# Four fused graph layers, 32 pairs of graphs: s_j of the last layer from diagonals that GpSimd builds, and another order of the software pipeline

**Trace summary.** One profiled execution on the slowest core, in us unless ns is written; L12 is line 12 of the kernel. 1 busy time (PEld: TensorE's weight loads), 2 busy tenths in 40 slices (PEclk: granted clock), 3 DMA queues, 4 the chain that ended last, 5 costly groups with the idle time before them and its releaser, 6 DMA issues.

```text
span 1108.5 us, 27466 instructions
## 1 busy us (share of the span) xinstructions
PE 1076.6 (97%) x8832; PEld 995.1 (90%) x8832; DVE 946.6 (85%) x3791; ACT 763.8 (69%) x2383; POOL 469.4 (42%) x755
## 2 busy tenths in 40 slices
PE   6899999999999999999999999999999999999994
PEld 5799999999999999999999999999999999999983
DVE  4899988988888988888988888888888888988874
ACT  4567677777677777677777677677677677677672
POOL 4754454344434344434344533444533444343311
PEclk9999999999999999999999999999999999999999
DMA  7120111111111111111111111111101110100001
GB/s 257 63 57 22 36 62 34 49 49 34 35 42 34 49 49 34 38 39 35 47 49 34 43 35 38 45 49 34 47 31 42 40 49 4 33 26 27 16 15 34
DMA packets 53685, 48.59 MB, mean 44 GB/s; under 512 B 13328, under 2 KB 49040, under 8 KB 53648
## 3 DMA queue, kind: packets, MB, share of 16 engines
q1 hardware_dynamic: 53648, 48.14, 14.3%
HBM read 39.73 MB, written 8.39 MB: 43 GB/s over the span
## 4 chain that ended last, share of the span: by engine, by line
PE 93%; DVE 4%; DMA 1%; ACT 1%; issue 1%; POOL 1%; SPq 0%; ACTq 0%; DVEq 0%; POOLq 0%
PE bank L428 23%; PE bank L430 22%; PE bank L429 22%; PE bank L515 6%; PE bank L531 5%; PE bank L522 5%; PE bank L483 4%; PE bank L592 2%; PE bank L697 1%; PE bank L703 1%; DMA vec_in<-in_columns 1%; DVE x L1218 0%; DVE h_m L1155 0%; PE bank L476 0%; DVE work L1278 0%
## 5 line engine op out<-in xcount | busy, mean ns | idle before, releaser
L803 ACT ACTIVATE work<-bank 128x512 f32<-128x512 f32 x256 | 149.7, 600 | 69.0 <-PE bank L522 46.1
L428 PE MATMUL bank<-xT_h_hi,Wqkv_hi 128*128 128x256 f32 x512 | 146.8, 287 | 0.0
L429 PE MATMUL bank<-xT_h_lo,Wqkv_hi 128*128 128x256 f32 x512 | 144.2, 282 | 0.0
L430 PE MATMUL bank<-xT_h_hi,Wqkv_lo 128*128 128x256 f32 x512 | 143.8, 281 | 0.0
L359 POOL TENSOR_TENSOR x2b<-x,bout_bc 128x512 f32<-128x512 f32 x32 | 41.6, 1299 | 223.0 <-DVE h_h L1305 222.9
L429 PEld LDWEIGHTS bank<-xT_h_lo,Wqkv_hi 128*128 128x128 f32 x512 | 96.5, 188 | 0.0
L428 PEld LDWEIGHTS bank<-xT_h_hi,Wqkv_hi 128*128 128x128 f32 x512 | 96.5, 188 | 0.0
L430 PEld LDWEIGHTS bank<-xT_h_hi,Wqkv_lo 128*128 128x128 f32 x512 | 96.3, 188 | 0.0
L428 PE MATMUL bank<-Wy_hi,xT_k_hi 128*128 128x258 f32 (+1 forms) x256 | 92.1, 360 | 2.5 <-DVE xT_k_lo L1326 1.4
L429 PE MATMUL bank<-Wy_lo,xT_k_hi 128*128 128x258 f32 (+1 forms) x256 | 87.1, 340 | 0.0
L430 PE MATMUL bank<-Wy_hi,xT_k_lo 128*128 128x258 f32 (+1 forms) x256 | 87.0, 340 | 0.0
(11 more groups left out here) (215 smaller groups left out, 3970.0 us busy)
## 6 DMA issues: line engine op xcount, KB each, us to landing
x0T<-in_x_T SPq DMA_DIRECT2D x32, 256.0 KB, 2.6
x<-in_x SPq DMA_DIRECT2D x32, 256.0 KB, 2.7
adj<-in_adj_rows SPq DMA_DIRECT2D x64, 128.0 KB, 2.1
out<-y SPq DMA_DIRECT2D x32, 256.0 KB, 2.3
adj0T<-in_adj_T SPq DMA_DIRECT2D x32, 128.0 KB, 2.0
adj1T<-in_adj_T SPq DMA_DIRECT2D x32, 128.0 KB, 2.0
...
```

The lines of the kernel that those rows point to most:

```text
L428: pe.matmul(o, lhs[0], rhs[0], start=first, stop=False, skip_group_check=skip)
L429: pe.matmul(o, lhs[0], rhs[1], start=False, stop=False, skip_group_check=skip)
L430: return pe.matmul(o, lhs[1], rhs[0], start=False, stop=last, skip_group_check=skip)
L803: return act.activation(dst, src, ACT.Copy)
```

**Starting point.**

- time before, median of 3: 1111.41 us (1110.32 to 1113.04)
- the profiled execution: its own time, its span: 1110.28 us, 1108.5 us
- TensorE (PE) busy: 1076.6 us, 97%
- VectorE (DVE) busy: 946.6 us, 85%
- ScalarE (ACT) busy: 763.8 us, 69%
- GpSimd (POOL) busy: 469.4 us, 42%
- granted TensorE clock, mean: 0.998

**Reference program.**

```python
# m: mean aggregation
agg = (adj @ x) / max(adj.sum(-1), 1e-6);  out = relu(concat(x, agg) @ W.T)
# a: attention with adj * exp(q k^T), one head, normalised by its row sum
# h: 8 heads of 64, softmax + adj + exp(-adj), then W_out
# k: three hops
Xw = X @ Wv + bv
sj = Xw @ aw[:d, 0];  si = Xw @ aw[d:, 0]
e = leaky_relu(sj[:, None, :] + si[:, :, None] + ab[0], 0.2)
transition = (A * exp(e)) / (sum(A * exp(e), -1) + 1e-12)
H = sum over k of Xk @ Wk[k] + bk[k], with Xk = transition @ Xk after each;  relu(H)
# after each layer: x = layernorm(x + layer(x, adj))
```

**Modification.** The s_j product changes: GpSimd splits the column of ks into an fp32r part and its rest and multiplies each with the identity (do_kdg), which gives two diagonal matrices for both graphs side by side; TensorE multiplies a matrix of ones with each of the two (two fp32r matmuls of 256 columns, summed in the same bank). Everything else computes what it did. Every engine has another order in the loop; stage m works on pair t+1 and stage k on pair t-3 in a turn t of TensorE's loop. The sequences of run-in and run-out, the order of the loads, the assignment of products to PSUM banks and the places of the waits differ too, and the warm-up matmuls (warm) are gone.

```diff
+        kdg, ksp, ksl = parts("kdg", G, N), (sb("ksp", G, dt=F32R),), sb("ksl", G)
+        ones_r = sb("ones_r", 128, dt=F32R)
...
-            do_Lx0T(0); dWm(); do_Lx0(0); dWa(); do_LadjT0(0); dWq(); do_Lx0T(1); dWp(); dWh(); do_LadjT1(0); do_Ladj2(0)
...
+            do_Lx0T(0); dWm(); dWp(); do_Ladj2(0); do_Ladj3(0); do_Lmask(0); do_Lx0T(1); do_LadjT0(0); do_Lx0(0); dWq(); dWa()
...
+            def do_kdg(n):
+                pool.wait_ge(S["ks"], n)
+                pool.tensor_tensor(ksp[0][:], ks[:, :, 1], ones[:, 0:G], ALU.mult).then_inc(S["kSp"], 1)
+                pool.tensor_tensor(kdg[0][:], ident[:].unsqueeze(1).broadcast_to([128, G, N]), ks[:, :, 1:2].broadcast_to([128, G, N]), ALU.mult)
+                pool.wait_ge(S["kSp"], n)
+                pool.tensor_tensor(ksl[:], ks[:, :, 1], as_f32(ksp[0][:]), ALU.subtract).then_inc(S["kSl"], 1)
+                pool.wait_ge(S["kSl"], n)
+                pool.tensor_tensor(kdg[1][:], ident[:].unsqueeze(1).broadcast_to([128, G, N]), ksl[:].unsqueeze(2).broadcast_to([128, G, N]), ALU.mult).then_inc(S["kdg"], 1)
...
-            with pool.Fori(8, pairs) as t:
-                do_x2b(t - 4); do_aRs(t - 3); do_hRs(t - 5); do_x1b(t - 2); do_mR(t - 1); do_mXlo(t + 1); do_mAlo(t + 1)
-                do_gM(t - 3); do_aP(t - 2); do_mix(t - 3); do_exs(t - 2); do_aPlo(t - 2); do_kRs(t - 6)
...
+            with pool.Fori(6, pairs) as t:
+                do_aRs(t - 2); do_x2b(t - 3); do_kdg(t - 4); do_mXlo(t + 1); do_aP(t - 1); do_mR(t); do_aPlo(t - 1); do_gM(t - 2)
+                do_x1b(t); do_hRs(t - 3); do_mAlo(t + 1); do_exs(t - 2); do_mix(t - 2); do_kRs(t - 4)
...
-                pe.wait_ge(S["ks"], n)
-                for g in range(G):
-                    mm = pe.matmul(bank_of("ksj")[:, g * N:(g + 1) * N], ks[:, g, 1:2].broadcast_to([128, 128]), ident[:], start=True, stop=True)
+                pe.wait_ge(S["kdg"], n)
+                for t in range(2):
+                    mm = pe.matmul(bank_of("ksj")[:, 0:G * N], ones_r[:], kdg[t][:].rearrange("p g n -> p (g n)"), start=t == 0, stop=t == 1)
...
-            pe.wait_ge(S["aEx"], 1); warm("aPV1", 9); pe.wait_ge(S["aVlo"], 1); pe.wait_ge(S["aPlo"], 1); do_aPV1(1)
...
-            with pe.Fori(7, pairs) as t:
-                pe.wait_ge(S["ev1"], t - 4); do_T10(t - 4); pe.wait_ge(S["aXf"], t - 2); do_aV(t - 2); do_mA0(t); do_mA1(t)
-                do_k0(t - 3); pe.wait_ge(S["aGT"], t - 2); do_k1(t - 3); do_aS(t - 2); pe.wait_ge(S["eT10"], t - 4); do_T01(t - 4)
-                do_kXT(t - 5); pe.wait_ge(S["aVlo"], t - 2); do_q1(t - 3); pe.wait_ge(S["mH1"], t); do_q0(t - 3)
-                pe.wait_ge(S["aEx"], t - 2); do_y20(t - 5); do_y21(t - 5); pe.wait_ge(S["eT01"], t - 4); do_T11(t - 4)
-                do_S0(t - 3); do_S1(t - 3); do_T00(t - 4); do_ksj(t - 5); do_PV1(t - 4); do_PV0(t - 4)
-                pe.wait_ge(S["kylo1"], t - 5); do_aPV0(t - 2); pe.wait_ge(S["x01"], t - 3); do_y011(t - 5)
-                pe.wait_ge(S["kz"], t - 5); do_aPV1(t - 2); pe.wait_ge(S["x11"], t - 3); do_mW1(t + 1); do_out1(t - 4)
-                do_out0(t - 4); do_kT(t - 5); do_aXT(t - 1); pe.wait_ge(S["aH1"], t - 2); do_y010(t - 5); do_v0(t - 3)
-                do_Ty1(t - 5); do_Ty0(t - 5); do_v1(t - 3); do_mW0(t + 1); do_aG(t - 1); do_TT1(t - 5); do_TT0(t - 5)
-                pe.wait_ge(S["ev0"], t - 3); do_x2T(t - 2)
...
-            pe.wait_ge(S["ev1"], 32); do_T10(32); pe.wait_ge(S["kH1"], 30); warm("kXT", 4); do_kXT(31); pe.wait_ge(S["eT10"], 32)
...
-            do_kT(31); do_y010(31); do_Ty1(31); do_Ty0(31); do_TT1(31); do_TT0(31); pe.wait_ge(S["kH1"], 31); warm("kXT", 11)
-            do_kXT(32); do_y20(32); do_y21(32); do_ksj(32); do_y011(32); do_kT(32); do_y010(32); do_Ty1(32); do_Ty0(32)
...
+            with pe.Fori(5, pairs) as t:
+                do_k0(t - 2); do_v1(t - 2); pe.wait_ge(S["hH1"], t - 3); pe.wait_ge(S["kH1"], t - 4); do_S0(t - 2); do_S1(t - 2)
+                pe.wait_ge(S["ev1"], t - 2); do_mW0(t + 1); do_aXT(t); do_kXT(t - 3); do_v0(t - 2); pe.wait_ge(S["x11"], t - 2)
+                do_mW1(t + 1); do_aG(t); do_mA0(t + 1); do_y21(t - 3); do_y20(t - 3); do_mA1(t + 1); pe.wait_ge(S["aXf"], t)
+                do_y011(t - 3); do_aV(t); pe.wait_ge(S["aGT"], t); do_x2T(t - 1); pe.wait_ge(S["mH1"], t + 1); do_T01(t - 2)
+                pe.wait_ge(S["kylo0"], t - 3); do_aS(t); pe.wait_ge(S["kylo1"], t - 3); do_y010(t - 3); do_ksj(t - 3)
+                pe.wait_ge(S["eT01"], t - 2); do_q1(t - 1); pe.wait_ge(S["aEx"], t); do_T11(t - 2); do_T00(t - 2); do_T10(t - 2)
+                pe.wait_ge(S["kz"], t - 3); do_k1(t - 1); do_PV0(t - 2); pe.wait_ge(S["eq1"], t - 1); do_PV1(t - 2); do_kT(t - 3)
+                do_q0(t - 1); pe.wait_ge(S["ek1"], t - 1); do_aPV0(t); pe.wait_ge(S["olo0"], t - 2); do_aPV1(t); do_out0(t - 2)
+                do_Ty1(t - 3); do_Ty0(t - 3); do_out1(t - 2); do_TT1(t - 3); do_TT0(t - 3)
...
+            do_y21(32); do_y20(32); do_y011(32); pe.wait_ge(S["kylo1"], 32); do_y010(32); do_ksj(32); do_kT(32); do_Ty1(32)
+            do_Ty0(32); do_TT1(32); do_TT0(32)
...
+                copy(ones_r[:], ones[:, 0:1].broadcast_to([128, 128]))
...
-            do_yN(30); do_k1hi1(31); do_k1hi0(31); do_kXhi(32); do_kyhi0(32); do_yN(31); do_kyhi1(32); do_kz(32); do_kNm(32)
...
+            do_kyhi0(32); do_kz(32); do_kNm(32); do_kThi(32); do_yN(31); do_k1hi1(32); do_k1hi0(32)
...
-            with dve.Fori(7, pairs) as t:
-                do_mN(t - 1); do_hN(t - 5); do_aVlo(t - 2); do_mH1(t); do_M00(t - 4); do_kXlo(t - 5); do_M11(t - 4); do_mH2(t)
-                do_kylo0(t - 5); do_ks(t - 5); do_kylo1(t - 5); do_x01(t - 3); do_x11(t - 3); do_x00(t - 3); do_x10(t - 3)
-                do_kE(t - 5); do_olo1(t - 4); do_olo0(t - 4); do_kW(t - 5); do_aH1(t - 2); do_M01(t - 3); do_hH1(t - 4)
-                do_kTlo(t - 5); do_aH2(t - 2); do_aXlo(t - 1); do_M10(t - 3); do_k1lo1(t - 5); do_k1lo0(t - 5); do_aN(t - 2)
-                do_hH2(t - 4); do_mL1(t + 1); do_aR(t - 1); do_mL0(t + 1); do_kH1(t - 5); do_hXlo(t - 2); do_kH2(t - 5)
...
+            with dve.Fori(5, pairs) as t:
+                do_x01(t - 2); do_hN(t - 3); do_x11(t - 2); do_x10(t - 2); do_aXlo(t); do_x00(t - 2); do_mL0(t + 1)
+                do_kXlo(t - 3); do_M01(t - 2); do_mL1(t + 1); do_M11(t - 2); do_aN(t - 1); do_mH1(t + 1); do_ks(t - 3)
+                do_kylo0(t - 3); do_kylo1(t - 3); do_M10(t - 2); do_hXlo(t - 1); do_M00(t - 2); do_mH2(t + 1); do_kE(t - 3)
+                do_kW(t - 3); do_aR(t); do_aVlo(t); do_mN(t + 1); do_olo0(t - 2); do_olo1(t - 2); do_kTlo(t - 3); do_aH1(t)
+                do_k1lo1(t - 3); do_k1lo0(t - 3); do_aH2(t); do_hH1(t - 2); do_kH1(t - 3); do_hH2(t - 2); do_kH2(t - 3)
```

More of the change, by code:

```diff
@@ L156, in build @@
         mcolg = maskT.rearrange("n (p g) -> p n g", g=G)
-        bank_A, bank_rows, bank_cols = (bank[b] for b in (0, 1, 2))
+        bank_A, bank_rows, bank_cols = (bank[b] for b in (6, 2, 5))
         every = slice(None)
@@ L267, in _ @@
[L267 to L272, removed]
@@ new lines, in _ @@
+            do_Lx0(4); do_LadjT1(3); do_Ladj2(2); do_Ladj3(1); do_Lx0(5); do_Lmask(2); do_Lx0T(6); do_LadjT1(4); do_LadjT0(6)
+            do_Ladj2(3); do_Lx0T(7); do_Ladj3(2); do_Lmask(3); do_Sy(0); do_Ladj2(4); do_LadjT1(5); do_Lx0(6); do_Lmask(4)
+            do_LadjT0(7)
+            with sp.Fori(8, pairs) as t:
+                do_Lx0T(t); do_LadjT1(t - 2); do_Lx0(t - 1); do_Ladj3(t - 5); do_Lmask(t - 3); do_Sy(t - 7); do_LadjT0(t)
+                do_Ladj2(t - 3)
+            do_LadjT1(30); do_Lx0(31); do_Ladj3(27); do_Lmask(29); do_Sy(25); do_Ladj2(29); do_LadjT1(31); do_Ladj3(28)
@@ L339, in do_x1b @@
             def do_x1b(n):
-                pool.tensor_tensor(x1b[:], x1[:], bv_bc[:].unsqueeze(1).broadcast_to([128, G, D]), ALU.add).then_inc(S["x1b"], 1)
+                before("aH1", n)
+                pool.tensor_tensor(x1b[:], x1[:], bv_bc[:].unsqueeze(1).broadcast_to([128, G, D]), ALU.add)
             def do_aP(n):
+                pool.wait_ge(S["LadjT1"], 16 * n)
                 pool.wait_ge(S["aEx"], n)
-                pool.wait_ge(S["LadjT1"], 16 * n)
                 pool.tensor_tensor(ap[:], ae[:], adj1T[:], ALU.mult).then_inc(S["aP"], 1)
@@ L376, in do_exs @@
                 pool.wait_ge(S["ex"], n)
-                before("mix", n)
                 pool.tensor_tensor(exs[:], ex[:], adj2[:], ALU.add).then_inc(S["exs"], 1)
             def do_mix(n):
-                pool.wait_ge(S["gM"], n)
-                before("M11", n)
+                pool.wait_ge(S["exs"], n)
                 pool.tensor_tensor(mix[:], exs[:], m2[:], ALU.mult).then_inc(S["mix"], 1)
@@ L402, in _ @@
[L402 to L406, removed]
@@ new lines, in _ @@
+            loH(); pool.wait_ge(S["edge_dve"], EDGE["aH2", 2]); do_aRs(2, edge=True); do_mAlo(4); do_aP(3); do_x1b(3); do_mR(4)
+            do_mXlo(5); do_aPlo(3); do_mAlo(5); do_gM(2); do_exs(2); do_mix(2); do_hRs(1)
```

(124 more changed lines are left out.)

411 lines of the change are left out of this document (151 added, 260 removed), and 23 rows, old and new, of tables (BANK, EDGE).

**Effect.** Run time stayed within half a per cent, down by 0.2%.

| | before | after |
|---|---|---|
| median | 1111.43 us (20 runs) | 1109.25 us (20 runs, 1108.0 to 1111.51) |
| ratio | | 0.998, 95% interval 0.9974 to 0.9987 |
| the profiled execution, its span | 1108.5 us | 1109.7 us |
| TensorE busy | 1076.6 us | 1070.1 us |
| GpSimd busy | 469.4 us | 508.4 us |

The kernel is 2.2 us faster, where 9.4 were forecast. The execution that was profiled after the change was the slowest of its 20 (1111.51 us), so its span lies above that of before. The turn is the distance between the starts of the s_j products of successive pairs.

What follows compares the result with a forecast made beforehand. The prediction took TensorE to bound the loop, so work removed from it is gained and work added to GpSimd hidden. Sum: 1111.4 - 9.6 - 1 + 1 = about 1102 us, 1095 to 1111 for 8 times in 10.

Steps and rivals of the forecast that it cites:

- The s_j product, 0.30 us a pair: In the loop on TensorE: two fp32r products take 0.24 us, not 0.54, saving 9.6 us over 32 pairs.
- The order of the loop, 1 us counted of a possible 5: In TensorE's turn: the other order may remove a 0.20 us pause before the hop-two product; 1 us counted, at most 5.
- The fear of the other side: Shallower order makes TensorE wait 0.5 us in each of 27 turns, plus 3 us at the ends: 1118 us; slower 0.11.
- GpSimd's diagonals hidden: In the loop: four more GpSimd multiplications, an estimated 2.5 us a pair, hidden on an engine more than half free.
- The warm-up matmuls filled waits only: Removed warm-up matmuls were taken to have filled only TensorE's waits; no time counted for them.
- The run-in as even: Before the loop: the new run-in was taken to cost the same as the old, no time counted.
- +1 us at the end: Last pair: diagonals before the last s_j product add about 2 us, pair 31's normalization (1.08 us) moves behind it; +1 net.

**Why the prediction was wrong.**

**The main cause.** The loop gained more than was forecast, and the run-in and run-out took most of it back. One turn went from 33.17 to 32.65 us, 0.52 less. Of that 0.31 is the s_j product: put alone into the old order it gave turns of 32.86 us. The other 0.21, by subtraction, is the new order. With 32 pairs at 0.31 and the 25 turns of the old loop at 0.21, 15.2 us are gained, and the median fell by 2.2 (1111.43 to 1109.25). So about 13 us were given back at the ends, where the forecast counted 1. That the time came out no further from the forecast is luck: the order of the loop brought 4.3 us more than was counted.

Where they went can be read in the two profiles, of which the one after is the slowest execution and gave back 16.4 us (15.2 plus 1.2 of longer span):

- The last pair, from its transposes to the end, takes 26.2 us against 21.2. Of the 5.0, 4.5 are busy time of TensorE (12.5 us against 8.0) at a granted clock of 0.57 against 0.87, and 0.5 is idle time.
- From 1000 us to those transposes TensorE idles 12.0 us against 3.3. In the old kernel 15 warm-up matmuls (products whose results nobody uses) filled 4.0 us more of the waits, so 4.7 us are new.
- In the run-in the granted clock is 0.91 and 0.96 over the first two 40 us, before 1.00. With 29.2 and 37.3 us of busy time that is an estimated 4 us.
- Against this stand 2.2 us of warm-up matmuls that are gone from the run-in. About 5 us of the 16.4 are not placed.

**The s_j product, 0.30 us a pair: right.** It took 0.24 us in place of 0.54, and the old loop with that product alone became 0.31 us shorter. It depends on the place. Put between the two halves of the head-value group, which runs in plain f32 on 64 columns of the array, the same product made the turn 0.23 us longer than before and the kernel 1123.35 us; the cut group cost 0.28 us more and s_j 0.43. The Trainium skill, "TensorEngine Tiling (Array Packing)", section "Key Properties", says that changing the tiling mode drains TensorE; the trace agrees, in that the array form goes from 128*64 to 128*128 and back there. The data type changes at the same places, and no run separates the two; elsewhere in the old loop a change from plain f32 to fp32r without a change of form costs 0.09 us, so the form need not be the whole of it.

**The order of the loop, 1 us counted of a possible 5: too small.** The pause of 0.20 us between two fp32r products is gone and TensorE is busy for 100.00 us of 100. The order was worth 0.21 us a turn, 5.3 us over 25 turns; that the pause is what it saved fits in size and was not tested. The fear of the other side, that the shallower order would make TensorE wait in each turn, did not come true.

**GpSimd's diagonals hidden: right in the loop, and they were mis-sized a little.** They take 1.63 us a pair, not 2.5, and TensorE never waits for them in the changed kernel. The new order has a part in that: in the old order TensorE waited 5.3 us for them at the two ends, 3.1 us of it in the last pair, and the kernel with that product alone took 1111.76 us, no faster than before.

**"The warm-up matmuls filled waits only": wrong at the end of the kernel.** There they also kept TensorE's clock at 2.4 GHz. Without them, after a wait of 4.57 us, the changed kernel's last pair runs at 1.2 GHz for most of its products: those of 256 columns start 0.21 us apart and no longer 0.12. With 18 of them put back ahead of the last transposes the kernel took 1106.98 us, 2.3 us less. Taken out of the kernel before they cost 3.5 us in the last pair of its profile and 1.4 in the median, which is not clear of its scatter. The Trainium skill, "TensorE: Matmul & The Clock Gate", section "Loop structure matters more than you think", says that the loop nest decides whether matmuls stay warm; the trace agrees in that the loop holds 1.00 throughout and the clock falls only in the ends.

**"The run-in as even": wrong in the profile.** TensorE idles as long in the first 80 us as before (13.5 and 13.8 us), but the granted clock is 0.91 and 0.96 and no longer 1.00. Over five profiles with the same run-in, a clock of 0.96 in place of 1.00 from 40 to 80 us went with 1.2 to 2.2 us. The missing warm-up matmuls are not shown to be the reason: some in three waits of the new run-in gained nothing (1107.55 against 1106.98 us), and the old run-in without its nine held 1.00.

**"+1 us at the end": wrong, and the costliest step.** It looked at the diagonals in the last pair, and they were not what TensorE waited for. What the sum left out is the run-out ahead of the last pair and the last pair's lower clock, together 9.7 us in the profiles (4.7 and 5.0). From 1000 us on the old run-out kept TensorE busy for 78.4 of 80 us, the new one for 71.5. Its longest waits there are for the LayerNorm result x and for the low part of its transposes, which stand close behind each other in the new order, with stages m and a no longer between. That this order is the cause is read from the trace alone. In the last pair the s_j product stands behind both big y products, and the wait for the transition matrix is 3.2 us, before 1.8; but a wait of 1.5 us for ks ahead of the s_j product is gone, so idle time hardly grew. Moving the product ahead of one of them cut the wait to 1.8 us and the last pair by 2.0 us in the profile, but its time (1108.16 us) can't be told from the changed kernel's. Moving other work of the last two pairs behind the output product did not help at all (1111.3 us). The last pair's loss is thus mostly the clock, and what would keep the clock up through it stays open: with the 18 warm-up matmuls it fell all the same in one profile.
